# A two-layer graph network on one core: SyncE copies half of the last gather group row by row, and the feature pass reads through a ring of eight groups

**Profile.** How to read it: one execution, slowest core, us unless ns; L and a number is a source line. 1 busy time by engine, 2 the same in 40 slices (tenths; PEclk the granted TensorE clock), 3 DMA queues, 4 the chain that set the end, 5 groups by cost and what they waited for, 6 DMA issues and landing times. The chain is left out here.

```text
span 2609.9 us, 43532 instructions
## 1 busy us (share of the span) xinstructions
PE 1893.9 (73%) x10214; PEld 1460.5 (56%) x10215; DVE 1348.7 (52%) x3584; ACT 622.0 (24%) x1021; POOL 1608.5 (62%) x1763
## 2 busy tenths in 40 slices
PE   4767676777677768676666666666665898999996
PEld 3767666666676667443333333333333343999995
DVE  5543344344434446654444444444444687777775
ACT  3211111111111114311111111111111665344444
POOL 6777777777777772777777777777777000950002
PEclk9988888888888889555555555555555899999998
DMA  4222222222222222543333334333433787344442
GB/s 106 73 65 71 72 63 73 71 63 71 66 70 72 63 59 74 166 136 113 112 127 118 113 112 130 114 113 112 131 114 109 251 289 264 110 149 145 145 145 82
DMA packets 131549, 295.74 MB, mean 113 GB/s; under 512 B 35837, under 2 KB 78354, under 8 KB 119200
## 3 DMA queue, kind: packets, MB, share of 16 engines
q1 hardware_dynamic: 73200, 140.32, 16.8%
q0 software_dynamic: 50176, 102.86, 15.2%
q10 hardware_dynamic: 8112, 51.91, 5.1%
HBM read 231.77 MB, written 63.18 MB: 113 GB/s over the span
## 5 line engine op out<-in xcount | busy, mean ns | idle before, releaser
L655 POOL DMA_INDIRECT G<-btab,srcT x784 | 739.7, 943 | 283.1 <-issue 182.3
L641 POOL DMA_INDIRECT G<-in_x,srcT x784 | 747.4, 953 | 246.8 <-issue 181.3
L738 PE MATMUL PS<-BIG,G 128*128 128x192 f32 x1568 | 349.3, 375 | 271.1 <-PEq L56 270.5
L864 PE MATMUL PS<-ident,G 128*128 128x128 f32 x784 | 213.2, 427 | 358.7 <-PEq L56 358.7
L738 PEld LDWEIGHTS PS<-BIG,G 128*128 128x128 f32 x1568 | 292.4, 216 | 304.5 <-issue 303.9
L864 PEld LDWEIGHTS PS<-ident,G 128*128 128x128 f32 x784 | 140.2, 217 | 452.4 <-issue 452.4
L1003 ACT ACTIVATE BIG<-PS 128x768 f32<-128x768 f32 x196 | 158.8, 810 | 790.0 <-ACTq L56 790.0
L749 PE MATMUL PS<-BIG 128*128 128x192 f32 (+1 forms) x1584 | 337.8, 377 | 0.4 <-PEq L56 0.4
L1271 DVE SCALAR_TENSOR_TENSOR BIG<-PS,dst0T,BIG 128x192 f32<-128x192 f32 x784 | 323.2, 415 | 6.9 <-DVEq L56 0.9
L749 PEld LDWEIGHTS PS<-BIG 128*128 128x128 f32 x1584 | 326.5, 232 | 0.5 <-issue 0.5
L1435 DVE TENSOR_SCALAR ohT<-PS,node_col 80x512 bf16<-80x512 f32 x196 | 146.4, 747 | 339.0 <-DVEq L56 335.2
(11 more groups left out here) (182 smaller groups left out, 1810.2 us busy)
## 6 DMA issues: line engine op xcount, KB each, us to landing
spill<-BIG ACTq DMA_DIRECT2D x49, 1024.0 KB, 4.3
BIG<-spill SPq DMA_DIRECT2D x94, 512.0 KB, 5.3
BIG<-spill SPq DMA_DIRECT2D x47, 1024.0 KB, 4.9
G<-in_x,srcT POOLq DMA_INDIRECT x784
G<-btab,srcT POOLq DMA_INDIRECT x784
typ_i<-in_edge_type SPq DMA_DIRECT2D x97, 128.0 KB
BIG<-atab SPq DMA_DIRECT2D x196, 60.0 KB
atab<-BIG SPq DMA_DIRECT2D x12, 384.0 KB, 2.9
```

What stands on the lines that cost most here:

```text
L641: nc.gpsimd.indirect_dma_start(out=G[:, g % 2, t, :], out_offset=None, in_=x, in_offset=bass.IndirectOffsetOnAxis(ap=srcT[:, TPG * g + t:T ...
L655: nc.gpsimd.indirect_dma_start(out=G[:, g % 2, t, :], out_offset=None, in_=btab[:, :], in_offset=bass.IndirectOffsetOnAxis(ap=srcT[:, TPG ...
L738: mm = pe.matmul(PS[:, 2 * c + q // 2, (q % 2) * ZW:(q % 2 + 1) * ZW], G[:, h, TPC * k + q, :], soh[:, p, TPC * c + q, :, :].rearrange("p ...
L864: pe.matmul(PS[:, 2 + k, q * TILE:(q + 1) * TILE], G[:, h, TPC * k + q, :], ident[:, :], start=(q == 0), stop=False, is_transpose=True, sk ...
```

**Old kernel.**

| what | before |
|---|---|
| time, median of 3 (range) | 2614.34 us (2608.06 to 2614.96) |
| the profiled execution | 2611.69 us, span 2609.9 us |
| first gather stage | from 10.9 us, last gather at 996.0 us |
| second gather stage | gathers from 1041.3 us to 2018.7 us |
| feature pass | its products from 2031.5 us to 2210.8 us |
| third pass and tail | from 2215 us to the end |

**Reference program.**

```python
agg = segment_sum(h[src] * norm, etype * n_nodes + dst)        # layer 0
node_repr = einsum('rnd,rdf->nf', agg, einsum('rb,bdf->rdf', w_comp, weight)) + h_bias + h @ loop_weight
x = layernorm(x + relu(node_repr))

e = (x[dst] - x[src]) @ theta_w.T + x[src] @ phi_w.T            # layer 1
e = relu(batchnorm(e, g0, b0))      # mean and variance over all edges
e = e @ fc1_w.T
e = relu(batchnorm(e, g1, b1))
agg = segment_sum(e, dst) / maximum(count(dst), 1)
out = layernorm(x + relu(agg + x))
```

**Change tried.** Three things change.

- SyncE loads the source numbers of the first 1024 edges of the last group (`early_src`) and, in each of the first 42 groups of the first gather stage, copies 24 rows of `x`, and in the 43rd the last 16, each by a DMA of its own, from DRAM to DRAM (`early_d`). It waits at each next group until they have landed. One DMA then loads them into `early`, GpSimd leaves out those 8 tiles (776 instead of 784 gathers), and TensorE reads `early` for them. For the second gather (`EARLY_B = 0`) nothing of the kind is done.
- `stage` has eight slots. The results of the last six groups of the second gather stage stay in slots of their own (they are still stored), and the feature pass starts with these and reads the other 43 groups whole, each into a slot of the ring, as many as eight ahead. `by_slots` unrolls it by eight.
- In the tail the layer-norm statistics of units 7 and 9 move from ScalarE to VectorE, and those of unit 8 the other way.

Four semaphores of the setup are merged into one.

```diff
+    SLOTS = 8
+    HELD = 6
+    FIRST_SLOT = 5
+    TURNS = NG // SLOTS
...
+        early_d = nc.dram_tensor("early_d", [P * TPP, D], F32, kind="Internal").ap()
...
+        early = sb("early", [P, TPP, D])
+        early_src = sb("early_src", [1, P * TPP], I32)
...
-        BIG_N = 15 * 1024
+        BIG_N = SLOTS * GROUP
...
-        stage = part(2 * GROUP).rearrange("p (s n) -> p s n", s=2)
+        stage = BIG[:, :].rearrange("p (s n) -> p s n", s=SLOTS)
+        part(2 * GROUP)
...
+        at[0] -= WPB * 3 * D
...
-        def by_pairs(eng, n, body):
-
-            body(0, 0, 0)
-            body(1, 1, 0)
-            with eng.Fori(1, n // 2) as i:
+        def by_pairs(eng, n, body, head=1, tail=0):
+
+            for i in range(2 * head):
+                body(i, i % 2, i // 2)
+            with eng.Fori(head, n // 2 - tail) as i:
                 body(2 * i, 0, i)
                 body(2 * i + 1, 1, i)
-            body(n - 1, 0, n // 2)
+            for i in range(n - 1 - 2 * tail, n):
+                body(i, i % 2, i // 2)
+
+        def by_slots(eng, body):
+
+            for i in range(SLOTS):
+                body(i, i, 0)
+            with eng.Fori(1, TURNS) as j:
+                for n in range(SLOTS):
+                    body(SLOTS * j + n, n, j)
+            body(NG - 1, 0, TURNS)
+
+        def slot_at(n):
+            return (FIRST_SLOT + n) % SLOTS
+
+        def held(i):
+            return isinstance(i, int) and i < HELD
+
+        def stage_of(g, h):
+            return slot_at(g - (NG - HELD)) if isinstance(g, int) and g >= NG - HELD else h
...
-        STATS_ACT = (1, 3, 5, 7, 9)
+        STATS_ACT = (1, 3, 5, 8)
...
+        EARLY_X, ROWS_X = TPP, 24
+        EARLY_B, ROWS_B = 0, 12
+
+        def early_rows(eng, table, r, n):
+
+            nodes = nc.values_load_multi_w_load_instructions(
+                early_src[0:1, bass.ds(r, n)], engines=[eng.engine], min_val=0, max_val=N - 1,
+                skip_runtime_bounds_check_because="it is a node")[1]
+            for j in range(n):
+                eng.dma_start(early_d[bass.ds(r + j, 1), :], table[bass.ds(nodes[j], 1), :]).then_inc(early_out, 16)
+
+        def early_part(g, part, parts, tiles, rows):
+
+            full = P * tiles // rows
+            if not tiles:
+                return 0, 0
+            if not isinstance(g, int) or g < full:
+                return rows * g + rows // parts * part, rows // parts
+            left = P * tiles - rows * full
+            if g == full and left:
+                assert left % parts == 0
+                return rows * full + left // parts * part, left // parts
+            return 0, 0
+
+        def early_landed(eng, g, tiles, rows):
+
+            full = P * tiles // rows
+            if not tiles:
+                return
+            if not isinstance(g, int) or 0 < g <= full:
+                take(eng, early_out, 16 * rows)
+            elif g == full + 1 and P * tiles > rows * full:
+                take(eng, early_out, 16 * (P * tiles - rows * full))
+
+        def load_early(eng, tiles):
+            eng.dma_start(early[:, 0:tiles, :], early_d[0:P * tiles, :].rearrange("(t p) d -> p t d", p=P)).then_inc(early_in, 16)
+
+        def rows_of(g, h, t, tiles):
+            return early[:, t, :] if last(g, NG) and t < tiles else G[:, h, t, :]
+
         def tile_windows(eng, g, body, before):
 
             with eng.If(eng.value_load(wide[0:1, bass.ds(g, 1)], min_val=0, max_val=NTW) >= 1):
                 before()
...
                             load_types(use + 1, [ROW] * TPC)
+                early_landed(sp, g, EARLY_X, ROWS_X)
+                for part in range(3):
+                    r, n = early_part(g, part, 3 if not isinstance(g, int) or g < P * EARLY_X // ROWS_X else 1, EARLY_X, ROWS_X)
+                    if n and (part == 0 or n == ROWS_X // 3):
+                        early_rows(sp, x, r, n)
+                if isinstance(g, int) and g == P * EARLY_X // ROWS_X + 1:
+                    load_early(sp, EARLY_X)
+            sp.dma_start(early_src[0:1, :], src[(NG - 1) * GROUP:(NG - 1) * GROUP + TPP * P].rearrange("(o e) -> o e", o=1)).then_inc(early_nodes_in, 16)
+            sp.wait_ge(early_nodes_in, 16)
             sp.sem_inc(xw_free, 2)
             first_pass(0, 0, 0)
             first_pass(1, 1, 0)
-            with sp.Fori(1, NG // 2 - 1) as i:
+            with sp.Fori(1, NG // 2 - 3) as i:
                 first_pass(2 * i, 0, i)
                 first_pass(2 * i + 1, 1, i)
-            for g in range(NG - 3, NG):
+            for g in range(NG - 7, NG):
                 first_pass(g, g % 2, g // 2)
...
+            sp.wait_ge(early_in, 16)
+            sp.wait_ge(bst_out[0], 16 * (NBU - NBU // 2))
+            sp.wait_ge(bst_out[1], 16 * (NBU // 2))
...
+            take(sp, dig_free, 2)
+            take(sp, aw_free, CPG)
             sp.wait_ge(stored[0], 16 * EVEN)
             sp.wait_ge(stored[1], 16 * ODD)
 
-            def load_halves(i, h, use):
-                if isinstance(i, int) and i < 2:
+            def load_slot(i, n, turn):
+                if held(i):
                     return
-                for n in range(2):
-                    c = slice(n * GROUP // 2, (n + 1) * GROUP // 2)
-                    take(sp, half_free)
-                    sp.dma_start(stage[:, h, c], spill[bass.ds(NG - 1 - i, 1), :, c].rearrange("o p n -> (o p) n")).then_inc(half_in[h][n], 16)
+                if not (isinstance(i, int) and i < SLOTS):
+                    take(sp, slot_free)
+                sp.dma_start(stage[:, slot_at(n), :], spill[bass.ds(NG - 1 - i, 1), :, :].rearrange("o p n -> (o p) n")).then_inc(slot_in[slot_at(n)], 16)
 
             def load_e(i, h, use):
                 if isinstance(i, int) and i < 2:
                     return
                 take(sp, st_free)
-                sp.dma_start(stage[:, h, :], spill[bass.ds(i, 1), :, :].rearrange("o p n -> (o p) n")).then_inc(st_in[h], 16)
-            by_pairs(sp, NG, load_halves)
-            take(sp, half_free, 4)
+                sp.dma_start(stage[:, h, :], spill[bass.ds(i, 1), :, :].rearrange("o p n -> (o p) n")).then_inc(slot_in[h], 16)
+            by_slots(sp, load_slot)
+            take(sp, slot_free, SLOTS)
             sp.sem_inc(st_free, 2)
             by_pairs(sp, NG, load_e)
...
+                        if g == NG - 1 and k < EARLY_X // TPC:
+                            continue
+                        take(pool, g_free, 1 + EARLY_X // TPC if g == NG - 1 and k == EARLY_X // TPC else 1)
                         for q in range(TPC):
                             t = TPC * k + q
                             nc.gpsimd.indirect_dma_start(
...
                 if 0 in chunks:
                     take(pe, soh_ready)
                 for c in chunks:
                     k = 2 * p + c
-                    reached(pe, "pe", x_gathered[CPG * h + k], 16 * TPC * (use + 1))
+                    if last(g, NG) and k < EARLY_X // TPC:
+                        reached(pe, "pe", early_in, 16)
+                    else:
+                        reached(pe, "pe", x_gathered[CPG * h + k], 16 * TPC * (use + 1))
                     if copied:
                         take(pe, z_copied)
...
                         take(pe, hot_ready)
-                    if k % 2 == (1 if first else 0):
-                        pe.sem_inc(half_free, 1)
+                    if k == (CPG - 1 if first else CPG // 2):
+                        pe.sem_inc(slot_free, 1)
                     take(pe, e2_free)
...
-                    act.activation(stage[:, h, k * CHUNK:(k + 1) * CHUNK], PS[:, 2 + k, :],
+                    act.activation(stage[:, stage_of(g, h), k * CHUNK:(k + 1) * CHUNK], PS[:, 2 + k, :],
                                    ACT.Copy).then_inc(act_self, 1)
                     take(act, act_self)
                     act.sem_inc(e_free, 1)
                     act.sem_inc(e_copied, 1)
                 act.sem_inc(dig_free, 1)
-                act.dma_start(spill[bass.ds(g, 1), :, :].rearrange("o p n -> (o p) n"), stage[:, h, :]).then_inc(stored[h], 16)
-            by_pairs(act, NG, store_e)
+                act.dma_start(spill[bass.ds(g, 1), :, :].rearrange("o p n -> (o p) n"), stage[:, stage_of(g, h), :]).then_inc(stored[h], 16)
+            by_pairs(act, NG, store_e, tail=HELD // 2)
...
-            def relu_e(i, h, use):
-                first = isinstance(i, int) and i == 0
-                for n in range(2):
-                    if not first_use(use):
-                        reached(act, "act", half_in[h][n], 16 * use)
+            def relu_e(i, n, turn):
+                s = slot_at(n)
+                if not held(i):
+                    reached(act, "act", slot_in[s], 16 * (turn + 1 if n >= HELD else turn))
+                for part in range(2):
                     take(act, hot_free)
-                    c = slice(n * GROUP // 2, (n + 1) * GROUP // 2)
-                    if first:
```

(132 more changed lines are left out.)

**Estimate beforehand.** GpSimd was taken to pace the first gather stage and TensorE to bound the feature pass. Gathers 6, feature pass 9 and tail 3 make 18 us off 2614, so 2596 us, 8 times in 10 between 2586 and 2622 us.

**Effect.** Slower: a run takes 4.0% more time than it did.

The changed kernel takes 2714.06 us (median of 8 runs, 2711.12 to 2717.11) against 2609.43 us of the kernel before (8 runs, 2605.87 to 2614.96): a ratio of 1.0397, 95% interval 1.0386 to 1.0409. It is 105 us slower.

A forecast was written before the change was run, and what follows sets the result against it.

The forecast's parts named there:

- the price of a row copy: SyncE, first gather stage: 0.47 us a row from four loads in 1.88 us, so 24 rows 11.3 of 20 us.
- The way to the other side: First gather stage: a row costing SyncE 1 us makes TensorE wait for node blocks, about 2850 us; slower 0.15.
- The gain of the gathers left out: First gather stage: 8 tiles fewer free 10.0 us of GpSimd; 7 us counted, less 1 us for SyncE's start wait.
- The feature pass: TensorE-bound pass: 392 matmuls need 168.6 of 179.9 us; ring recovers 9 of 11.3 us waits, VectorE's moments keep the rest.
- The tail: End of the kernel: VectorE waits 4.45 us for ScalarE's statistics; one unit fewer on ScalarE gives about 3 us.

**Why the prediction was wrong.**

**The main cause.** The kernel is slower because SyncE needs 0.83 us for each of the rows it copies. 24 of them take 20.0 us, and with the node block, the edge types, the register loads ahead of the first row and the waits for landing (0.9 us a pair) a pair of groups takes SyncE 46.5 us, while GpSimd's gathers take 40.0 us for the pair. The node block that TensorE needs for each group is issued by the same engine behind the rows, so TensorE waited up to 11 us for it, the places in `G` came free late, and the last gather of the stage fell from 996 to 1104 us. Shown by taking the rows away: with all else of the change in place the kernel took 2599.1 us, so the rows cost 115 us of 2714.1. That it is SyncE's time and not the copies' traffic is shown by two runs: with 12 rows a group instead of 24 the whole loss was gone (2594.1 us), and with all rows kept but the node blocks and types issued by ScalarE the gathers ran at full pace beside the same packets (last gather at 986.4 us). That last kernel took 2617.5 us all the same, as SyncE, which there also waited 1.4 us a group for its copies to land, ended its rows only at 1001 us and TensorE stood 21.0 us for them in the last group.

**The step that failed: the price of a row copy.** The prediction took 0.47 us for a row from four loads of edge types in 1.88 us, made 11.3 us of 24 rows, and expected register loads and addresses to fit in the other 8.7 us of a group. The trace has 833 ns for a row, 1.8 times as much. Those loads were the wrong row to read: an edge-type load holds SyncE for 325 ns and a row copy for 521 ns, though it moves 512 bytes against 128 KB. Address arithmetic (64 ns and two moves of 29 ns), an eighth of a 525 ns register load and the gaps make the rest. The prediction kept only 0.36 us a row for all of that together, and did not charge the landing waits and the node block; the rows alone are 20.0 us, all that a group has, and these, with the types, add some 3 us more.

**The way to the other side was named, and mis-sized.** The prediction said that 1 us for a row would make 26 us a group and about 2850 us. The mechanism, TensorE waiting for node blocks, is the one that happened. The price was 0.83 us, a group 23.3 us, and the charge by its own way of counting 43 x 3.3 = 142 us. TensorE turned the node block of group 42 146 us later than in the kernel before. That of the last group, 48, came 118 us later: no rows are left by then, and TensorE works through groups that are already gathered, in 11 to 21 us each. The whole gather stage lost 112 us. The chance of 0.15 for slower was too low for a step whose margin hung on a cost read from another kind of DMA.

**The gain of the gathers left out was mis-sized too.** The prediction counted 7 us from 8 gathers (10.0 us of GpSimd), less 1 us for a wait at the start. With three DMAs of 8 neighbouring rows a group in place of 24 copies of one (the choice of the rows left out) GpSimd was done 8.3 us before it was with no rows copied, but the next stage began only 0.8 us earlier, because TensorE was busy 22.2 of the last 24.3 us. The prediction used TensorE's average of 73% over the stage; what counts is its work behind the last chunk of the group before, 21.3 of 26.5 us already in the kernel before. The best seen for this half of the change, 12 rows a group for 4 tiles, is worth 5.0 us against no rows (2594.1 against 2599.1 us) in the medians, of which the traces show 2.4 us in the gather stage; where the rest lies is not shown.

**The feature pass was right in size, and wrong on what keeps the rest.** The prediction said that TensorE needs 168.6 us for 392 matmuls, loses 11.3 us to late halves, gets 9 us back from the ring, and that VectorE's moments keep the other 2 us. With the rest of the change and no rows the span from the first to the last product fell from 179.3 to 170.0 us, 9.3 us, and 8.6 us in the changed kernel. VectorE kept nothing: TensorE then had no wait inside the pass. What stays above 168.6 us lies at its start, where the granted clock was 0.76 in ten us and 1.00 behind them; TensorE had stood 6 us before its first product.

**The tail was right.** The prediction gave 3 us for one unit's statistics less on ScalarE; VectorE's wait there fell from 4.45 to 1.26 us, and the stretch from the feature pass to the end from 399.1 to 395.4 us, 3.7 us. With no rows copied these two parts together brought 11 us in the medians; the traces give 9.3 and 3.5 us. They were not isolated from each other by a run, only by the traces.

**What to carry to other kernels.**

An engine that only issues DMAs has a time budget per loop turn, and anything else issued behind the new work inherits its delay. Price an issue by the same kind of DMA, with its address from a register, and add the register loads and the waits for landing; if the sum comes near the turn's length, count on the loss of every turn. Halving the work per turn cost a fraction of the hoped-for gain here and saved all of the loss.

Before paying for work taken off an engine at the end of a stage, look at what the next engine has left to do there. Ten us of gathers left out brought the next stage forward by 0.8 us, and five us by 2.4 us, since TensorE had about 21 us of products left either way.

**What the runs showed of the hardware.**

A small DMA can hold its issuing engine longer than a large one. A row of 512 bytes from DRAM to DRAM held SyncE for 521 ns, eight rows cut into 32-byte pieces for 592 ns, and a load of 128 KB of edge types for 325 ns. The row copies also came out as many packets: 99666 - 65856 = 33810 more on the hardware queue for 1024 rows, 33 a row. The Trainium skill, "DMA: Bandwidth & Descriptors", section "Why a DMA increments its semaphore by 16 and not by 1", says that a transfer is spread over as many as 16 engines where its shape divides so. The record of each row copy in the trace has a destination of 16 elements of 32 bytes, which agrees. Two sides of 16 pieces and one packet would be the 33; that this is how the 33 come about is not shown.

The granted clock of TensorE in the stretch from 60 to 980 us was 0.86 before and 0.79 in the changed kernel, where TensorE stood idle more; with the same traffic and the node blocks on ScalarE it was 0.85. Within one group of the changed kernel it differs too: behind a wait of 9.3 us 16 products took 5.43 us, and 10 us later 16 of the same products took 2.84 us (granted clock 0.59 from 504 to 514 us and 1.00 from 514 to 522).

```profile
506.45 0.45 PE L871 MATMUL PS<-ident,xn 128*128 128x128 f32 x1 [9.31 <-PEq L56]
506.94 5.43 PE L833 MATMUL PS<-BIG,G 128*128 128x192 f32 x16
...
517.04 2.84 PE L833 MATMUL PS<-BIG,G 128*128 128x192 f32 x16 [1.17 <-PEq L56]
```

This did not set the pace, as SyncE, whose turn of 46.5 us sets it, waited only for its own copies.
